# Two fused convolution layers on one core: convolution halves and rows of h put in pairs, relus shared by two engines

## The chip, the core and the metric

The kernel runs on one core of a Trainium2 chip. The metric is the device time of one execution in microseconds (us); lower is better. TensorE (PE) does the matrix products and writes them to eight PSUM banks; ScalarE (ACT) and VectorE (DVE) read these and write to SBUF; GpSimd (POOL) copies and adds within SBUF; SyncE (SP) issues all DMAs.

## What is computed

Input x is 32 images of 16 channels, 256 x 256, float32. Two layers follow one another:

```
y   = conv3x3(x, conv_w)                      # 16 -> 16 channels
h   = relu(w1 . y + b1)                       # 16 -> 128 channels, per pixel
x1  = x + (w2 . h + b2)                       # 128 -> 16
c1  = relu(conv3x3(x1, d1) + e1)              # 16 -> 16
out = conv3x3(c1, d2) + e2 + x1
```

## The kernel before

The images are stacked into four stripes and cut into 129 blocks of 8 picture rows (BLOCKS). Everything of a block is float32 in tiles of [128 partitions, 4, 512]. `rounds` calls `step(n)` 133 times on each engine; a step works on several blocks at different depths, as a software pipeline. The order on each engine is written out by hand, and semaphores tie the engines together.

In a round TensorE goes through eight segments (numbered i = 1 to 8), each followed by one row of h (`hidden(n, i)`, the 16 -> 128 product of hid number m = 8n + i - 8):

1. `update` of block n-2, rows 2 and 3 (128 -> 16)
2. and 3. `conv0_` of block n, halves 0 and 1 (x -> y)
4. `conv2_` of block n-4, half 1
5. `update` of block n-1, rows 0 and 1
6. `conv1_` of block n-2, half 0
7. `conv2_` of block n-3, half 0
8. `conv1_` of block n-2, half 1

A convolution half is 24 float32 matmuls on tiles of 64 x 32 of the array (48 in the profile, two passes each), four or eight at a time side by side. An update segment is 16 matmuls on 128 x 32 tiles (32 in the profile). A row of h is 8 float32r matmuls on 32 x 128 tiles, four with the high part of the weights (mix_hi), four with the low part (mix_lo).

The eight banks are four pairs. A segment writes one pair, `seg_pair(i)` = (1 - i) % 4; the row of h behind it writes the next two, of which ScalarE empties the first by a relu on both banks (line 383) and VectorE the second (line 433). ScalarE also turns y into `ya` and `yb` (lines 388, 392) and does the relu of c1 on the whole pair (`relu_c1`, line 397). VectorE makes `y_low` (y minus its rounded part, line 438), adds the update to x (`add_update`, line 447) and makes the output (`add_x1`, line 455).

`emptied(n, i)` lets PE wait until what segment i wrote has been read. `before_segment` waits for VectorE's relu of the row of h two segments earlier, and `hidden` waits for ScalarE's relu of the row just before:

```
emptied(n, i - 1)
if m > 0:
    pe.wait_ge(relu_act, m)
```

GpSimd waits for all of x1 or of c1 of a block, copies it to `x1_turned` or `c1_turned`, and SyncE then puts parts of other partitions over it with two DMAs (`turn_odd`, lines 159 and 160). Conv1 reads x1_turned and conv2 reads c1_turned. In the trace these are called x_turned and c_turned, and hid rows are named hid.

Of the kernel before, what the change touches and what calls it, by code (L numbers as in the profile page):

```python
# [19 lines left out]
HIDS = 8 * BLOCKS  # L20
HID_RING = 5
# [21 lines left out]
def seg_pair(i):  # L43

    return (1 - i) % 4


def build_program(nc, xs, xr, conv0_w, conv1_w, conv2_w, mix1_w, mix2_w, mix1_b, x1_b, c1_b, out_b,
# [3 lines left out]
    with ExitStack() as ctx:  # L52
# [63 lines left out]
        c1_ready = sem("c1_ready")  # L116
# [84 lines left out]
        def _(pool):  # L201
# [3 lines left out]
            def step(n):  # L205
# [18 lines left out]
        def _(pe):  # L224
# [40 lines left out]
            def update(n, j, pair):  # L265
                pe.wait_ge(relu_act, 8 * n + 2 * j + 2)
                pe.wait_ge(relu_dve, 8 * n + 2 * j + 2)
# [7 lines left out]
            def emptied(n, i):  # L275
# [13 lines left out]
                if i == 5 and exists(n - 1):  # L289
                    pe.wait_ge(x1_ready, 4 * (n - 1) + 2)  # L290
                if i == 6 and exists(n - 2):
                    pe.wait_ge(c1_ready, 2 * (n - 2) + 1)
                if i == 7 and exists(n - 3):
                    pe.wait_ge(out_ready, 2 * (n - 3) + 1)
                if i == 8 and exists(n - 2):
                    pe.wait_ge(c1_ready, 2 * (n - 2) + 2)

            def before_segment(n, i):

                if hids(8 * n + i - 9) > 0:  # L300
                    pe.wait_ge(relu_dve, hids(8 * n + i - 9))
                if 8 * n + i - 10 >= HIDS:
                    emptied(n, i - 4)
                    emptied(n - 1, i)

            def hidden(n, i):
# [6 lines left out]
                emptied(n, i - 1)  # L313
                if m > 0:
                    pe.wait_ge(relu_act, m)
                if n <= LAG and m > 2:
                    pe.wait_ge(relu_dve, m - 2)
                pair = seg_pair(i)
                tile = (ya, yb)[row][b % 2]
                for weights in (mix1_hi, mix1_lo):  # L320
                    for c in range(DUOS):
                        rows = slice(QUAD * c, QUAD * (c + 1))
                        last = nc.tensor.matmul(banks[:, 2 * ((pair + 1 + c // 2) % 4) + c % 2, :], weights[rows, :],  # L323
# [3 lines left out]
            def step(n):  # L327
                if exists(n - 2):
                    before_segment(n, 1)
                    update(n - 2, 2, seg_pair(1))  # L330
                    update(n - 2, 3, seg_pair(1))
                hidden(n, 1)
                if exists(n):
                    before_segment(n, 2)
                    pe.wait_ge(x_loaded[0], 16 * n + 16)
                    conv0_(0, seg_pair(2))
                hidden(n, 2)
                if exists(n):
                    before_segment(n, 3)
                    pe.wait_ge(x_loaded[1], 16 * n + 16)  # L340
                    conv0_(1, seg_pair(3))
                hidden(n, 3)
                if exists(n - 4):
# [19 lines left out]
                hidden(n, 7)  # L363
# [3 lines left out]
                if n == 0:  # L367
                    pe.wait_ge(weights_loaded, 16 * LOADS)
                    pe.wait_ge(mix1_split, 2)
                    pe.wait_ge(cleared, 1)  # L370
# [6 lines left out]
        def _(act):  # L377
            def relu_hidden(n, i):
                m = hid_at(n, i)
                if m is not None:  # L380
                    pair = (seg_pair(i) + 1) % 4
                    act.wait_ge(h_done, m + 1)
                    nc.scalar.activation(hid[m % HID_RING][:, 0:2, :], banks[:, 2 * pair:2 * pair + 2, :], ACT.Relu,  # L383
                                         bias=mix1_bias[:, 0:1]).then_inc(relu_act, 1)
# [194 lines left out]
```

## Time and profile before

| | |
|---|---|
| median of 3 runs | 3790.96 us (3790.89 to 3791.9) |
| the profiled execution | 3789.17 us |
| its span, first to last instruction | 3787.4 us |
| granted TensorE clock, mean | 0.995 |
| TensorE busy | 3738.7 us, 99% |
| VectorE busy | 2282.3 us, 60% |
| ScalarE busy | 1888.8 us, 50% |
| GpSimd busy | 1221.5 us, 32% |

The time of an execution includes little beside its span. Busy time of TensorE counts overlapping matmuls once; a matmul's own duration is longer than the distance to the next group.

### The profile page before, as it was taken

The page shows a single profiled execution, that of the slowest core. Times are in us where ns is not written, and L with a number is a line of the kernel's source. Part 1 is how long each engine was busy: PE and PEld are TensorE (multiplying, and loading weights), DVE is VectorE, ACT ScalarE, POOL GpSimd, SP SyncE. Part 2 cuts the span into 40 slices and gives each one's busy share as a digit, 9 for nine tenths or more (in the row PEclk, how much of TensorE's full clock was granted, in tenths as well). Part 3 has the DMA queues.
Part 4 walks back from the last instruction along what each step waited for, and adds up shares of the span by engine and source line. Part 5 has one row for each costly group of instructions (what it writes and reads, how often), then busy time and mean ns, then how long its engine had stood idle before and what let it go on. Part 6 is the DMA issues. An engine that isn't in the chain of part 4 may idle for free.

```text
span 3787.4 us, 117061 instructions
## 1 busy us (share of the span) xinstructions
PE 3738.7 (99%) x53664; PEld 1173.5 (31%) x53664; DVE 2282.3 (60%) x2068; ACT 1888.8 (50%) x1807; POOL 1221.5 (32%) x521
## 2 busy tenths in 40 slices
PE   6999999999999999999999999999999999999998
PEld 2333333333333333333333333333333333333332
DVE  4666666665666566666666666665666566666664
ACT  3555545554455455445554545554454555445553
POOL 2323333332333233333323333332333233233321
PEclk8999999999999999999999999999999999999999
DMA  6677677667777776777677677767767766777773
GB/s 189 203 226 221 218 214 233 219 211 219 225 222 211 228 220 214 217 228 224 209 222 224 217 214 233 220 210 223 222 220 212 231 218 212 218 227 223 210 223 127
DMA packets 169254, 819.84 MB, mean 216 GB/s; under 512 B 36032, under 2 KB 36672, under 8 KB 102720
## 3 DMA queue, kind: packets, MB, share of 16 engines
q1 hardware_dynamic: 168768, 812.35, 69.4%
q8 instruction: 428, 7.01, 0.8%
q14 instruction: 58, 0.48, 0.0%
HBM read 406.41 MB, written 135.27 MB: 143 GB/s over the span
## 4 chain that ended last, share of the span: by engine, by line
PE 98%; issue 1%; DMA 0%; DVE 0%; SPq 0%; ACT 0%; POOLq 0%; POOL 0%
PE banks L231 56%; PE banks L270 24%; PE banks L323 18%; DMA x_sb<-xs 0%; DVE y_low L438 0%; DMA yb<-y_low 0%; ACT hid L383 0%; SPq L192 0%; ACT ya L388 0%; SPq L155 0%; DVE hid L433 0%; DMA c_turned<-c_sb 0%; POOLq L52 0%; SPq L156 0%; POOL x_turned L209 0%
## 5 line engine op out<-in xcount | busy, mean ns | idle before, releaser
L383 ACT ACTIVATE hid<-banks,mix_bias 128x1024 f32<-128x1024 f32 x1032 | 1150.3, 1115 | 1151.7 <-PE banks L323 1151.7
L433 DVE TENSOR_SCALAR hid<-banks,mix_bias 128x1024 f32<-128x1024 f32 x1032 | 1317.9, 1277 | 482.4 <-PE banks L323 482.3
L231 PE MATMUL banks<-x_sb,conv 64*32 64x510 f32 (+1 forms) x18576 | 1445.4, 594 | 7.9 <-DMA x_sb<-xs 7.9
L270 PE MATMUL banks<-hid,mix 128*32 128x512 f32 x8256 | 942.5, 597 | 0.8 <-DVE hid L433 0.8
L213 POOL TENSOR_SCALAR xr_sb<-xr_sb,x_bias_at 128x1024 f32<-128x1024 f32 x258 | 731.1, 2847 | 458.7 <-DMA xr_sb<-xr 458.7
L218 POOL COPY c_turned<-c_sb 128x2048 f32<-128x2048 f32 x129 | 243.9, 1890 | 1806.0 <-ACT c_sb L397 1806.0
L231 PE MATMUL banks<-c_sb,conv 64*32 64x510 f32 (+1 forms) x6192 | 721.3, 594 | 9.0 <-DMA c_turned<-c_sb 9.0
L231 PE MATMUL banks<-c_turned,conv 64*32 64x510 f32 (+1 forms) x6192 | 721.3, 594 | 0.0
L231 PE MATMUL banks<-x_turned,conv 64*32 64x510 f32 (+1 forms) x6192 | 718.9, 592 | 0.0
L438 DVE TENSOR_TENSOR y_low<-banks,ya 128x1024 fp32r<-128x1024 f32 x258 | 315.9, 1225 | 457.9 <-ACT ya L388 457.9
L447 DVE SCALAR_TENSOR_TENSOR x_sb<-banks,x_keep,xr_sb 128x512 f32<-128x512 f32 x516 | 387.3, 751 | 333.9 <-PE banks L270 325.5
L231 PEld LDWEIGHTS banks<-x_sb,conv 64*32 64x32 f32 x18576 | 394.7, 106 | 389.6 <-issue 386.3
L397 ACT ACTIVATE c_sb<-banks,c_bias_at 128x1024 f32<-128x1024 f32 x258 | 288.0, 1116 | 443.3 <-PE banks L231 443.3
L455 DVE SCALAR_TENSOR_TENSOR out_sb<-banks,out_bias,x_sb 128x1024 f32<-128x1024 f32 x258 | 331.3, 1284 | 218.0 <-PE banks L231 218.0
L270 PEld LDWEIGHTS banks<-hid,mix 128*32 128x32 f32 x8256 | 242.3, 110 | 563.3 <-issue 476.7
L388 ACT CAST ya<-banks 128x1024 fp32r<-128x1024 f32 x258 | 261.7, 1014 | 272.5 <-PE banks L231 272.5
L209 POOL COPY x_turned<-x_sb 128x2048 f32<-128x2048 f32 x129 | 244.5, 1895 | 283.6 <-DVE x_sb L447 283.6
L231 PEld LDWEIGHTS banks<-c_sb,conv 64*32 64x32 f32 x6192 | 189.0, 106 | 391.5 <-issue 345.2
L231 PEld LDWEIGHTS banks<-x_turned,conv 64*32 64x32 f32 x6192 | 188.5, 106 | 378.9 <-issue 378.9
L323 PE MATMUL banks<-ya,mix_hi 32*128 32x512 f32 x2064 | 262.0, 497 | 21.2 <-DMA yb<-y_low 11.9
L392 ACT CAST yb<-ya 128x1024 fp32r<-128x1024 f32 x258 | 269.7, 1045 | 0.1
L323 PE MATMUL banks<-yb,mix_hi 32*128 32x512 f32 x2064 | 261.0, 496 | 5.3 <-ACT hid L383 3.6
(17 smaller groups left out, 1008.8 us busy)
## 6 DMA issues: line engine op xcount, KB each, us to landing
x_sb<-xs SPq DMA_DIRECT2D x258, 1024.0 KB, 8.8
xr_sb<-xr SPq DMA_DIRECT2D x129, 1024.0 KB, 5.3
out<-out_sb SPq DMA_DIRECT2D x258, 512.0 KB, 5.2
ya<-y_low SPq DMA_DIRECT2D x516, 128.0 KB, 3.9
yb<-y_low SPq DMA_DIRECT2D x516, 128.0 KB, 4.2
x_turned<-x_sb SPq DMA_DIRECT2D x257, 256.0 KB, 3.9
c_turned<-c_sb SPq DMA_DIRECT2D x257, 256.0 KB, 2.4
x_turned<-out_sb SPq DMA_DIRECT2D x1, 256.0 KB, 3.6
```

The lines of the kernel that those rows point to most:

```text
L213: nc.gpsimd.tensor_scalar(xr_sb[n % 2][:, k::2, :], xr_sb[n % 2][:, k::2, :], x1_bias_at[:, 2 * n + k:2 * n + k + 1], None, ALU.add).then_ ...
L231: return nc.tensor.matmul(to[:, :, w], weights[rows, tap, :], src[:, :, r], start=(step == 0), stop=(step == 2))
L270: last = nc.tensor.matmul(bank(pair, j % 2, c), mix2[:, row, :], hid[(8 * n + 2 * j + row) % HID_RING][:, c, :], start=(row == 0), stop=(r ...
L323: last = nc.tensor.matmul(banks[:, 2 * ((pair + 1 + c // 2) % 4) + c % 2, :], weights[rows, :], tile[rows, j, :], start=(weights is mix1_h ...
L383: nc.scalar.activation(hid[m % HID_RING][:, 0:2, :], banks[:, 2 * pair:2 * pair + 2, :], ACT.Relu, bias=mix1_bias[:, 0:1]).then_inc(relu_a ...
L388: nc.scalar.copy(ya[n % 2][:, 2 * q:2 * q + 2, :], banks[:, 2 * pair:2 * pair + 2, :]).then_inc(y_hi, 1)
L392: nc.scalar.copy(yb[n % 2][:, 2 * q:2 * q + 2, :], ya[n % 2][:, 2 * q:2 * q + 2, :].bitcast(f32)).then_inc(y_hi_b, 1)
L397: nc.scalar.activation(c1_sb[n % 2][:, 2 * k:2 * k + 2, :], banks[:, 2 * pair:2 * pair + 2, :], ACT.Relu, bias=c1_bias_at[:, bass.ds(2 * n ...
L433: nc.vector.tensor_scalar(hid[m % HID_RING][:, 2:4, :], banks[:, 2 * pair:2 * pair + 2, :], mix1_bias[:, 0:1], 0.0, ALU.add, ALU.max).then ...
L438: nc.vector.tensor_tensor(y_low[:, 2 * q:2 * q + 2, :], banks[:, 2 * pair:2 * pair + 2, :], ya[n % 2][:, 2 * q:2 * q + 2, :].bitcast(f32), ...
L447: nc.vector.scalar_tensor_tensor(x1_sb[n % X1_RING][:, 2 * k + q, :], banks[:, 2 * pair + k, :], x1_keep[:, bass.ds(2 * n + k, 1)], xr_sb[ ...
L455: nc.vector.scalar_tensor_tensor(out_sb[:, 2 * k:2 * k + 2, :], banks[:, 2 * pair:2 * pair + 2, :], out_bias[:, 0:1], x1_sb[n % X1_RING][: ...
```

## The change

TensorE's order becomes: update (1), h1, conv0 (2), h2, conv0 (3), h3, then conv2 (4) and conv1 (5) in a row, h4 and h5 in a row, update (6), h6, then conv2 (7) and conv1 (8) in a row, h7 and h8 in a row. So conv1's first half is now segment 5 and the update of block n-1 is segment 6. ScalarE and VectorE follow the same order.

The bank pairs stand in two tables, for segments and for rows of h. A row of h writes pair HID_PAIR[i] and the one after it.

The relu of c1 is split: ScalarE does the pair's first bank, VectorE its second, each 128 x 512. So is the relu of h4 and h7 (SHARED): each engine does one bank of the first pair and then one of the second, so that an update may start on the first bank (`relus_first`) and ask for the other bank later (`second_bank`). `relus(m)` converts a number of rows of h into a number of relus. `rows_emptied(n, i)` waits for both engines' relus of all rows up to h number i. The ring of hid buffers grows from 5 to 6.

```diff
-HID_RING = 5
+HID_RING = 6
-def seg_pair(i):
-
-    return (1 - i) % 4
+SEG_PAIR = {1: 0, 2: 3, 3: 2, 4: 1, 5: 2, 6: 3, 7: 2, 8: 3}
+HID_PAIR = {1: 1, 2: 0, 3: 3, 4: 3, 5: 1, 6: 0, 7: 0, 8: 2}
+
+SHARED = (4, 7)
+
+
+def relus(m):
+
+    return m + m // 8 * len(SHARED) + sum(m % 8 > i for i in SHARED)
+
+
+def relus_first(m):
+
+    return relus(m) + 1
...
                 if exists(n - 2):
-                    pool.wait_ge(c1_ready, 2 * (n - 2) + 2)
+                    pool.wait_ge(c1_act, 2 * (n - 2) + 2)
+                    pool.wait_ge(c1_dve, 2 * (n - 2) + 2)
...
+            def rows_emptied(n, i):
+
+                if i < 1:
+                    n, i = n - 1, i + 8
+                made = hids(8 * n + i - 7)
+                if made > 0:
+                    pe.wait_ge(relu_act, relus(made))
+                    pe.wait_ge(relu_dve, relus(made))
 
             def before_segment(n, i):
 
-                if hids(8 * n + i - 9) > 0:
-                    pe.wait_ge(relu_dve, hids(8 * n + i - 9))
-                if 8 * n + i - 10 >= HIDS:
-                    emptied(n, i - 4)
-                    emptied(n - 1, i)
...
+                elif i == 1:
+                    if n > 1:
+                        pe.wait_ge(relu_act, relus_first(8 * n - 9))
+                elif i == 2:
+                    rows_emptied(n, 0)
+                elif i == 3:
+                    rows_emptied(n, 1)
+                elif i == 4:
+                    rows_emptied(n, 2)
+                elif i == 5:
+                    emptied(n, 3)
+                elif i == 6:
+                    if n > 0:
+                        pe.wait_ge(relu_act, relus_first(8 * n - 4))
+                elif i == 7:
+                    rows_emptied(n, 5)
+                elif i == 8:
+                    emptied(n, 6)
+
+            def second_bank(n, i):
+
+                if i == 1 and n > 1:
+                    pe.wait_ge(relu_dve, relus_first(8 * n - 9))
+                if i == 6 and n > 0:
+                    pe.wait_ge(relu_dve, relus_first(8 * n - 4))
...
-                emptied(n, i - 1)
-                if m > 0:
-                    pe.wait_ge(relu_act, m)
-                if n <= LAG and m > 2:
-                    pe.wait_ge(relu_dve, m - 2)
-                pair = seg_pair(i)
+                if i == 1:
+                    rows_emptied(n, 0)
+                if i == 2:
+                    rows_emptied(n, 1)
+                    emptied(n, 1)
+                if i == 3:
+                    rows_emptied(n, 2)
+                    emptied(n, 2)
+                if i == 4:
+                    rows_emptied(n, 3)
+                if i == 5:
+                    emptied(n, 4)
+                    emptied(n, 5)
+                    if not exists(n - 2):
+                        emptied(n, 3)
+                if i == 6:
+                    rows_emptied(n, 5)
+                if i == 7:
+                    rows_emptied(n, 6)
+                if i == 8:
+                    emptied(n, 7)
+                    emptied(n, 8)
...
                 if exists(n - 4):
                     before_segment(n, 4)
                     if exists(n - 3):
                         pe.wait_ge(c1_copied, TURN * (n - 2))
-                    conv2_(n - 4, 1, seg_pair(4))
+                    conv2_(n - 4, 1, SEG_PAIR[4])
+                if exists(n - 2):
+                    before_segment(n, 5)
+                    pe.wait_ge(x1_copied, TURN * (n - 1))
+                    conv1_(n - 2, 0, SEG_PAIR[5])
...
                 hidden(n, 4)
+                hidden(n, 5)
                 if exists(n - 1):
-                    before_segment(n, 5)
-                    update(n - 1, 0, seg_pair(5))
-                    update(n - 1, 1, seg_pair(5))
-                hidden(n, 5)
-                if exists(n - 2):
                     before_segment(n, 6)
-                    pe.wait_ge(x1_copied, TURN * (n - 1))
-                    conv1_(n - 2, 0, seg_pair(6))
+                    update(n - 1, 0, SEG_PAIR[6])
+                    second_bank(n, 6)
+                    update(n - 1, 1, SEG_PAIR[6])
                 hidden(n, 6)
                 if exists(n - 3):
                     before_segment(n, 7)
                     pe.wait_ge(c1_copied, TURN * (n - 2))
-                    conv2_(n - 3, 0, seg_pair(7))
+                    conv2_(n - 3, 0, SEG_PAIR[7])
+                if exists(n - 2):
+                    before_segment(n, 8)
+                    conv1_(n - 2, 1, SEG_PAIR[8])
                 hidden(n, 7)
-                if exists(n - 2):
-                    before_segment(n, 8)
-                    conv1_(n - 2, 1, seg_pair(8))
...
                 hidden(n, 8)
...
             def relu_c1(n, k, pair):
                 act.wait_ge(conv1_done, 2 * n + k + 1)
-                nc.scalar.activation(c1_sb[n % 2][:, 2 * k:2 * k + 2, :], banks[:, 2 * pair:2 * pair + 2, :], ACT.Relu,
-                                     bias=c1_bias_at[:, bass.ds(2 * n + k, 1)]).then_inc(c1_ready, 1)
+                nc.scalar.activation(c1_sb[n % 2][:, 2 * k, :], banks[:, 2 * pair, :], ACT.Relu,
+                                     bias=c1_bias_at[:, bass.ds(2 * n + k, 1)]).then_inc(c1_act, 1)
...
+            def relu_c1(n, k, pair):
+                dve.wait_ge(conv1_done, 2 * n + k + 1)
+                nc.vector.tensor_scalar(c1_sb[n % 2][:, 2 * k + 1, :], banks[:, 2 * pair + 1, :],
+                                        c1_bias_at[:, bass.ds(2 * n + k, 1)], 0.0, ALU.add, ALU.max).then_inc(c1_dve, 1)
```

In the new code `emptied(n, 5)` waits for both relus of conv1's half 0 and `emptied(n, 8)` for those of half 1. The relus of h4 and h7 on ScalarE and VectorE loop over the two pairs with one bank each; the other rows of h stay as they were.

## Rows read from the trace of the kernel before

**Rows 1.** The page: span, busy time of each engine (first us, then share and instructions), and the chain that ended last.

```profile
span 3787.4 us, 117061 instructions
...
PE 3738.7 (99%) x53664; PEld 1173.5 (31%) x53664; DVE 2282.3 (60%) x2068; ACT 1888.8 (50%) x1807; POOL 1221.5 (32%) x521
...
PE 98%; issue 1%; DMA 0%; DVE 0%; SPq 0%; ACT 0%; POOLq 0%; POOL 0%
```

**Rows 2.** Timeline of PE in a round: start, duration (us), line, operation, count.

```profile
1802.72 3.64 PE L270 MATMUL banks<-hid,mix 128*32 128x512 f32 x32
...
1817.16 3.64 PE L270 MATMUL banks<-hid,mix 128*32 128x512 f32 x32
1820.74 0.50 PE L323 MATMUL banks<-yb,mix_hi 32*128 32x512 f32 x4
...
1821.40 2.80 PE L231 MATMUL banks<-x_sb,conv 64*32 64x512 f32 x48
1824.13 0.50 PE L323 MATMUL banks<-ya,mix_hi 32*128 32x512 f32 x4
1824.47 0.40 PE L323 MATMUL banks<-ya,mix_lo 32*128 32x512 f32 x4
...
1827.53 0.51 PE L323 MATMUL banks<-yb,mix_hi 32*128 32x512 f32 x4
...
1828.20 0.62 PE L231 MATMUL banks<-c_sb,conv 64*32 64x512 f32 x2
...
1831.60 3.64 PE L270 MATMUL banks<-hid,mix 128*32 128x512 f32 x32
```

**Rows 3.** Timeline of PE at the end of the kernel, two joined halves.

```profile
3761.37 0.62 PE L231 MATMUL banks<-x_turned,conv 64*32 64x510 f32 x2
...
3761.80 0.62 PE L231 MATMUL banks<-c_sb,conv 64*32 64x512 f32 x2
...
3764.37 0.62 PE L231 MATMUL banks<-x_turned,conv 64*32 64x512 f32 x2
```

**Rows 4.** Timeline of VectorE (DVE) in the same round.

```profile
1821.54 1.27 DVE L433 TENSOR_SCALAR hid<-banks,mix_bias 128x1024 f32<-128x1024 f32 x1
1825.36 1.23 DVE L438 TENSOR_TENSOR y_low<-banks,ya 128x1024 fp32r<-128x1024 f32 x1 [2.54 <-ACT ya L388]
1826.50 1.27 DVE L433 TENSOR_SCALAR hid<-banks,mix_bias 128x1024 f32<-128x1024 f32 x1
...
1831.11 1.28 DVE L455 SCALAR_TENSOR_TENSOR out_sb<-banks,out_bias,x_sb 128x1024 f32<-128x1024 f32 x1
```

**Rows 5.** The page's groups: line, operation, shapes, count | busy us, mean ns | idle before.

```profile
L383 ACT ACTIVATE hid<-banks,mix_bias 128x1024 f32<-128x1024 f32 x1032 | 1150.3, 1115 | 1151.7 <-PE banks L323 1151.7
L433 DVE TENSOR_SCALAR hid<-banks,mix_bias 128x1024 f32<-128x1024 f32 x1032 | 1317.9, 1277 | 482.4 <-PE banks L323 482.3
...
L447 DVE SCALAR_TENSOR_TENSOR x_sb<-banks,x_keep,xr_sb 128x512 f32<-128x512 f32 x516 | 387.3, 751 | 333.9 <-PE banks L270 325.5
...
L455 DVE SCALAR_TENSOR_TENSOR out_sb<-banks,out_bias,x_sb 128x1024 f32<-128x1024 f32 x258 | 331.3, 1284 | 218.0 <-PE banks L231 218.0
```

**Rows 6.** Timeline near the start, a row of h that waited.

```profile
50.86 1.11 ACT L383 ACTIVATE hid<-banks,mix_bias 128x1024 f32<-128x1024 f32 x1 [0.89 <-PE banks L323]
...
52.03 0.50 PE L323 MATMUL banks<-yb,mix_hi 32*128 32x512 f32 x4 [1.22 <-ACT hid L383]
...
52.37 0.45 PE L323 MATMUL banks<-yb,mix_lo 32*128 32x512 f32 x4
```

**Rows 7.** Timeline of ScalarE (ACT) in the same round.

```profile
1824.31 1.01 ACT L388 CAST ya<-banks 128x1024 fp32r<-128x1024 f32 x1 [1.67 <-PE banks L231]
1825.22 1.12 ACT L383 ACTIVATE hid<-banks,mix_bias 128x1024 f32<-128x1024 f32 x1
```

**Rows 8.** DMA of x_turned: the issue in that round, and all its landings.

```profile
1824.16 0.59 SPq L160 DMA_DIRECT2D x_turned<-x_sb  x1
...
DMA to landing us min/median/max: 2.3/3.9/6.1
```

More of the change, by code:

```diff
@@ L312, in hidden @@
                     pe.wait_ge(y_copied, Y_COPIES * (b + 1))
-                emptied(n, i - 1)
-                if m > 0:
-                    pe.wait_ge(relu_act, m)
-                if n <= LAG and m > 2:
-                    pe.wait_ge(relu_dve, m - 2)
-                pair = seg_pair(i)
+                if i == 1:
+                    rows_emptied(n, 0)
+                if i == 2:
[18 more added lines that the diff above has]
+                    emptied(n, 8)
+                    if not exists(n - 2):
+                        emptied(n, 2)
+                        emptied(n, 3)
+                        emptied(n, 6)
                 tile = (ya, yb)[row][b % 2]
@@ L322, in hidden @@
                         rows = slice(QUAD * c, QUAD * (c + 1))
-                        last = nc.tensor.matmul(banks[:, 2 * ((pair + 1 + c // 2) % 4) + c % 2, :], weights[rows, :],
+                        last = nc.tensor.matmul(banks[:, 2 * ((HID_PAIR[i] + c // 2) % 4) + c % 2, :], weights[rows, :],
                                                 tile[rows, j, :], start=(weights is mix1_hi), stop=(weights is mix1_lo))
@@ L329, in step @@
                     before_segment(n, 1)
-                    update(n - 2, 2, seg_pair(1))
-                    update(n - 2, 3, seg_pair(1))
+                    update(n - 2, 2, SEG_PAIR[1])
+                    second_bank(n, 1)
+                    update(n - 2, 3, SEG_PAIR[1])
                 hidden(n, 1)
@@ L379, in relu_hidden @@
                 m = hid_at(n, i)
[L380 to L384, printed above, removed]
+                if m is None:
+                    return
+                pairs = (HID_PAIR[i], (HID_PAIR[i] + 1) % 4)
+                act.wait_ge(h_done, m + 1)
+                if i in SHARED:
+                    for at, pair in enumerate(pairs):
+                        nc.scalar.activation(hid[m % HID_RING][:, 2 * at, :], banks[:, 2 * pair, :], ACT.Relu,
+                                             bias=mix1_bias[:, 0:1]).then_inc(relu_act, 1)
+                else:
+                    nc.scalar.activation(hid[m % HID_RING][:, 0:2, :], banks[:, 2 * pairs[0]:2 * pairs[0] + 2, :],
+                                         ACT.Relu, bias=mix1_bias[:, 0:1]).then_inc(relu_act, 1)
             def high(n, q, pair):
@@ L429, in relu_hidden @@
                 m = hid_at(n, i)
-                if m is not None:
-                    pair = (seg_pair(i) + 2) % 4
-                    dve.wait_ge(h_done, m + 1)
-                    nc.vector.tensor_scalar(hid[m % HID_RING][:, 2:4, :], banks[:, 2 * pair:2 * pair + 2, :],
+                if m is None:
+                    return
+                pairs = (HID_PAIR[i], (HID_PAIR[i] + 1) % 4)
+                dve.wait_ge(h_done, m + 1)
+                if i in SHARED:
+                    for at, pair in enumerate(pairs):
+                        nc.vector.tensor_scalar(hid[m % HID_RING][:, 2 * at + 1, :], banks[:, 2 * pair + 1, :],
+                                                mix1_bias[:, 0:1], 0.0, ALU.add, ALU.max).then_inc(relu_dve, 1)
+                else:
+                    nc.vector.tensor_scalar(hid[m % HID_RING][:, 2:4, :], banks[:, 2 * pairs[1]:2 * pairs[1] + 2, :],
                                             mix1_bias[:, 0:1], 0.0, ALU.add, ALU.max).then_inc(relu_dve, 1)
+            def relu_c1(n, k, pair):
+                dve.wait_ge(conv1_done, 2 * n + k + 1)
+                nc.vector.tensor_scalar(c1_sb[n % 2][:, 2 * k + 1, :], banks[:, 2 * pair + 1, :],
+                                        c1_bias_at[:, bass.ds(2 * n + k, 1)], 0.0, ALU.add, ALU.max).then_inc(c1_dve, 1)
             def low(n, q, pair):
```

67 lines of the change are left out of this document (39 added, 28 removed).

## The prediction

> **What bounds the kernel now.** I read the page first [rows 1]: TensorE is busy for 3738.7 of 3787.4 us, VectorE for 60% and ScalarE for 50%. The chain that ended last is 98% TensorE [rows 1]. So the span is TensorE's own sequence, and a wait counts only where TensorE itself stands. The PE timeline of a round then gives the sequence in detail [rows 2]. From one update segment to the next of its kind, 1802.72 to 1831.60, a round takes 28.88 us, and nothing in it waits. It is six convolution halves at 2.73 us (1821.40 to 1824.13), two update segments at 3.57 (1817.16 to 1820.74) and eight rows of h at 0.67 (1820.74 to 1821.40): 16.38 + 7.14 + 5.36 = 28.88. The reader is to see that each of the 16 stretches starts by a change of the shape of tile (64\*32, 32\*128, 128\*32).
>
> The profiled execution took 3789.17 us beside its span of 3787.4. The median of the runs is 3790.96, 1.8 above it, and I add this at the end.
>
> **Gain: two joins of convolution halves a round.** The end of the trace shows such a join already, where no rows of h are left: the last group of conv1 starts at 3761.37, the next half's first at 3761.80, and that half is over after 2.57 us, at 3764.37 [rows 3]. A half between two rows of h takes 2.73 [rows 2]. So each join saves 2.73 - 2.57 = 0.16 us, two of them 0.32 a round. The weights differ across the join and that costs nothing.
>
> **Two joins of rows of h.** In 2.57 us a half sends six groups of two passes, 0.43 each, so one pass over 512 columns takes about 0.21. A row of h is two such passes (mix_hi, mix_lo), 0.43, and yet takes 0.67 [rows 2]. The other 0.24 is what a joined second row could save at the most (an estimate). But the second row may only start once its banks are empty. Its HID_PAIR covers the pair that the convolution half just ahead of the first row wrote: h5 uses pairs 1 and 2, and conv1 half 0 wrote pair 2; h8 uses 2 and 3, and conv1 half 1 wrote 3. So PE's second row waits for the relu of c1 on both engines. I count from the start of the first row of h:
> - VectorE took a half's result up 2.91 us after that half's start (1828.20 to 1831.11), which is 0.18 after the next row of h starts (2.73) [rows 2, 4].
> - The relu of one bank on VectorE, 128x512: no row has it. An operation on 1024 columns of a bank pair takes 1.277 us, the update's add on 512 takes 0.751 [rows 5]. The nearest row is that one, and I take 0.75; the bounds are 0.64 (half of 1.277) and 1.277.
> - From the release to PE's start: ScalarE's relu of 50.86 with 1.11 ends at 51.97, and the next row starts at 52.03 [rows 6]; with VectorE's releases in view I take 0.07.
>
> The second row starts at 0.18 + 0.75 + 0.07 = 1.00, where it started at 0.67 before. A row that waited is not shorter: the one of 52.03 has its second pass 0.34 later, as the undisturbed ones [rows 2, 6]. So nothing of the 0.24 is gained, and 0.33 is lost at each join, 0.66 a round.
>
> ScalarE's bank of c1 is as unmeasured: 1.115 for 1024 columns [rows 5]. By VectorE's proportion, 0.751 to 1.284, a half costs 0.65; the bounds are 0.56 and 1.115. With 0.65 it is ready before VectorE's.
>
> What is late next is the update behind the second row. It waits for ScalarE's first bank of the first row: that row's result is there at 0.79 (h1 starts at 1820.74, VectorE's relu of it at 1821.54, ScalarE's a little sooner [rows 2, 4]). ScalarE starts its next instruction 0.10 before the one ahead ends (1824.31 + 1.01 against 1825.22 [rows 7]), so it is free by 0.18 + 0.65 - 0.10 = 0.73, and the bank is free at 0.79 + 0.65 + 0.07 = 1.51. The second row ends at 1.67. Covered, by 0.16. VectorE's bank is wanted only four groups, 1.7 us, later. The add of x1 for conv2's half ahead of it starts 2.91 after that half's start and lasts 1.28, over long before conv1's half ends.
>
> **A new wait at the third row of h.** Before, h3 waited only for ScalarE's part of h2, as only that bank pair is written again. In the new code rows_emptied(n, 2) asks for both engines, and the two counters cover everything up to h2. VectorE's part is late by its queue: conv0's half ends, ScalarE writes ya (1824.31, 1.01), VectorE then y_low (1825.36, 1.23), and only behind it the relu of h2, which starts at 1826.50 and lasts 1.27, until 1827.77 [rows 4, 7]. The third row of h started at 1827.53 [rows 2]. It would now start at 1827.77 + 0.07 = 1827.84, 0.31 later. None of these instructions, nor their order up to there, is changed, and they all hang on the start of the same conv0 half, so the delay returns in every round. Before, this same relu was wanted only by conv2 at 1828.20, with 0.36 to spare. Behind the waiting row stand conv2 and everything else.
>
> **Edits at no cost.** The sixth buffer of h, and the order of the two engines elsewhere, follow TensorE and are covered: in the new order VectorE's work between two TensorE deadlines is shorter than the stretches (its share is 60% [rows 1]). Without this cover a late relu of h6 or h8 would stall the rows behind it; both have over 1.5 us. GpSimd now waits for two counters for c_turned, which come 0.36 sooner after the convolution's end than the 1.115 relu did. Its wait stands in the same place in its queue and in that of SyncE. Conv1's first half moves ahead: after update (1817.16) it started 18.7 later (2 x 3.57 + 3 x 2.73 + 5 x 0.67), now some 14.0 later (10.37 + 0.31 for h3, 0.67, then 2.60 of conv2). The second DMA of x_turned is issued at 1824.16 and lands 3.9 later, 10.9 after the update's start, with the slowest of all at 13.1 [rows 8]. Covered by 3.1, at worst 0.9.
>
> **Sum.** A round: -0.32 (convolutions) + 0.66 (h behind c1) + 0.31 (h3) = +0.65 us. There are 129 blocks; the rounds at the ends lack a part each, so I count 127: +82.6. At the start of the kernel two rows of h in a row no longer wait for each other, which I put at -3 in all (an estimate: rows of h stood idle there, as the one of 52.03 for 1.22 [rows 6]). +80 on 3789.2 is 3869; with the 1.8 to the median, 3871.
>
> Bounds: a VectorE bank at 0.64 takes 0.11 off each join, -28, so 3843; with 5 to 8 for the h3 delay and the ends, 3835. On the other side small delays of 0.04 to 0.1 at each of three places give +15 to +35, so 3905.
>
> **A rule of the Trainium skill, against this.** [Rows 2, 3] show 0.16 less for a half without a change of tile shape. The Trainium skill, TensorEngine Tiling (Array Packing), section Key Properties, says that a change of tiling mode drains the engine. The trace agrees in kind. By that rule alone four fewer changes a round would make the kernel faster; the sum of it is rival 1. On a bank's price: the Trainium skill, VectorE: DVE Perf Modes, section on the TRN2 errata, gives 120 cycles and one a column from PSUM at 0.96 GHz; that makes 0.66 us for 512 columns (an estimate) and the sum would be 0.18 a round less. It makes 1.19 for 1024, where the trace has 1.277, and the trace's row is used.
>
> **Rivals.**
> 1. *The joins pay* (the other side). Nothing waits at the second row: -0.32 - 0.48 = -0.80 a round, with the h3 delay -0.49; times 127 and the -3 of the ends, 3726; without the h3 delay 3686. For it: the drains are real. Against it: the relu of c1 would have to take 0.31 us or less for no wait at all, and 0.43 for a kernel no slower than before (h5 at 0.68), where half of a 1024 relu alone is 0.56 and 0.64. Chance 0.06.
> 2. *ScalarE's banks are dear.* With a price a for each, its first bank of the first row is free at 0.15 + 2a once a is over 0.71. It decides from a = 0.76, where this passes 1.67. At 0.88, the middle of 0.65 and 1.115, it is 1.91, so +0.24 at two places, 254 times: 3932; at 1.115, 4051. VectorE's bank at its upper bound of 1.277 is the same case: 0.53 more at each join, 4005. For it: ScalarE now issues two instructions where one stood; against it: VectorE's 0.751. Chance 0.09.
> 3. *x_turned comes late* for conv1, now 4.7 us nearer to its DMA. It decides above 7 us to landing (6.1 was the slowest); at 8, 1.0 a round, 4000. Chance 0.03.
> 4. *No change:* waits and joins cancel, at h5 0.68 after h4, or h3 not held and the relus cheap. About 3791. Chance 0.02.
>
> The forecast itself has the other 0.80, with 3835 to 3905 as its range; it leaves out rivals 1 to 4 and is the range I give. Faster by over 0.2% (about what a measurement of this kernel tells from no change): 0.06, within it 0.02, slower 0.92.
>
> **What would show it.** A round of 29.53 us; the second conv half of each pair starting 2.57 to 2.60 after the first; h5 and h8 1.00 after h4 and h7, each with idle time ahead that is released by the relu of c1 on VectorE; h3 3.04 after the start of the conv0 half ahead of it (2.73 before), released by VectorE's relu of h2; the updates not waiting. It is wrong if h5 follows h4 by 0.6, if the updates wait on ScalarE, or if PE waits for a DMA in each round.

## The result and the profile after

The changed kernel takes 3904.65 us (median of 4 runs, 3902.08 to 3909.02); the kernel before, run beside it, took 3790.93. The ratio is 1.0303, with a 95% interval of 1.0286 to 1.0319: slower by 3.0%, or 114 us. The forecast was slower by 80 us, 3871; the measured time stands at the very end of the range (3835 to 3905); as a ratio, 1.0303 is a little past the end, 3905 / 3790.96 = 1.0301. All 34 us between the two have to be accounted for.

The page of the changed kernel answers to [rows 1] and [rows 5]; the profiled execution took 3906.88 us:

```profile
span 3905.1 us, 118222 instructions
...
PE 3726.8 (95%) x53664; PEld 1218.9 (31%) x53664; DVE 2492.3 (64%) x2584; ACT 1804.9 (46%) x2065; POOL 1222.4 (31%) x521
...
PE 91%; DVE 5%; issue 2%; DMA 0%; SPq 0%; ACT 0%; POOL 0%; POOLq 0%
...
L475 ACT ACTIVATE c_sb<-banks,c_bias_at 128x512 f32<-128x512 f32 x258 | 177.6, 689 | 983.9 <-PE banks L245 983.9
...
L522 DVE TENSOR_SCALAR c_sb<-banks,c_bias_at 128x512 f32<-128x512 f32 x258 | 193.7, 751 | 336.3 <-PE banks L245 336.3
...
L514 DVE TENSOR_SCALAR hid<-banks,mix_bias 128x512 f32<-128x512 f32 x516 | 361.3, 742 | 2.4 <-PE banks L393 2.4
...
L458 ACT ACTIVATE hid<-banks,mix_bias 128x512 f32<-128x512 f32 x516 | 327.0, 685 | 3.0 <-PE banks L393 3.0
```

TensorE still does the same 53664 matmul instructions, but its busy share is down from 99% to 95%, and the chain now has 5% of VectorE in it, all of it the relu of c1 at line 522. That relu was not in the chain of before. The new operations have rows now: a bank of 512 columns takes 0.689 us on ScalarE and 0.751 on VectorE for c1, 0.685 and 0.742 for h. I had taken 0.65 and 0.75.

The waits of PE, largest first (us in total, times, longest):

```profile
PE banks L393 <- DVE c_sb L522: 93.1, 255, 0.7
PE banks L393 <- issue: 47.0, 129, 12.1
```

255 waits for VectorE's c1, two a round; 129 named "issue", one a round (the longest of them, 12.1, stands once at the start, where the kernel before waited 11.9 for a DMA). The timeline of a round shows both (times from the span's start, columns as in [rows 2]):

```profile
1799.91 3.64 PE L284 MATMUL banks<-hid,mix 128*32 128x512 f32 x32
1803.48 0.50 PE L393 MATMUL banks<-ya,mix_hi 32*128 32x512 f32 x4
...
1804.14 0.62 PE L245 MATMUL banks<-c_sb,conv 64*32 64x512 f32 x2
...
1806.73 0.60 PE L245 MATMUL banks<-x_turned,conv 64*32 64x512 f32 x2
...
1809.44 0.51 PE L393 MATMUL banks<-yb,mix_hi 32*128 32x512 f32 x4
...
1810.56 0.51 PE L393 MATMUL banks<-ya,mix_hi 32*128 32x512 f32 x4 [0.39 <-DVE c_sb L522]
...
1811.23 3.64 PE L284 MATMUL banks<-hid,mix 128*32 128x512 f32 x32
1814.80 0.51 PE L393 MATMUL banks<-yb,mix_hi 32*128 32x512 f32 x4
...
1818.87 2.80 PE L245 MATMUL banks<-x_sb,conv 64*32 64x512 f32 x48
1821.94 0.51 PE L393 MATMUL banks<-yb,mix_hi 32*128 32x512 f32 x4 [0.27 <-issue]
...
1827.91 0.50 PE L393 MATMUL banks<-ya,mix_hi 32*128 32x512 f32 x4
...
1828.98 0.51 PE L393 MATMUL banks<-yb,mix_hi 32*128 32x512 f32 x4 [0.34 <-DVE c_sb L522]
...
1829.65 3.64 PE L284 MATMUL banks<-hid,mix 128*32 128x512 f32 x32
```

From 1799.91 to 1829.65 (update to update of the same kind) the round is 29.74, and 29.75 in most of the others, where it was 28.88 [rows 2]. The reader is to see four things:
- The joined halves behind h6 (1803.48) run from 1804.14 over 1806.73 to 1809.44: 5.30 for both, where two apart took 5.46. The second starts 2.59 after the first.
- h4 to h5 is 1827.91 to 1828.98, 1.07; h7 to h8 is 1809.44 to 1810.56, 1.12. Forecast for both was 1.00.
- From the second row to the update there is 0.67 in both cases (1810.56 to 1811.23, 1828.98 to 1829.65): the update doesn't wait.
- h3 starts 3.07 after the conv0 half ahead of it (1818.87 to 1821.94). Before it was 2.73, forecast was 3.04.

VectorE in the same stretch:

```profile
1809.62 0.75 DVE L522 TENSOR_SCALAR c_sb<-banks,c_bias_at 128x512 f32<-128x512 f32 x1 [1.28 <-PE banks L245]
...
1819.42 1.23 DVE L527 TENSOR_TENSOR y_low<-banks,ya 128x1024 fp32r<-128x1024 f32 x1 [2.54 <-ACT ya L466]
1820.56 1.28 DVE L517 TENSOR_SCALAR hid<-banks,mix_bias 128x1024 f32<-128x1024 f32 x1
...
1828.09 0.75 DVE L522 TENSOR_SCALAR c_sb<-banks,c_bias_at 128x512 f32<-128x512 f32 x1 [1.28 <-PE banks L245]
```

The relu of h2 ends at 1820.56 + 1.28 = 1821.84, and h3 starts 0.10 later, so I read the row named "issue" as this wait; experiment 1 tests it. The relus of c1 end at 1810.37 and 1828.84, 0.19 and 0.14 ahead of h8 and h5. The forecast had 0.07 for all three.

### The profile page after: what moved, and what is told of

Its sections match the earlier page's. It is cut to its first block, busy times and chain, and to the rows that moved or that the text cites. A ratio compares the mean times of both kernels' runs of the same rounds, so it can differ in the third digit from the quotient of the medians.

```text
span 3905.1 us, 118222 instructions
## 1 busy us (share of the span) xinstructions
PE 3726.8 (95%) x53664; PEld 1218.9 (31%) x53664; DVE 2492.3 (64%) x2584; ACT 1804.9 (46%) x2065; POOL 1222.4 (31%) x521
## 4 chain that ended last, share of the span: by engine, by line
PE 91%; DVE 5%; issue 2%; DMA 0%; SPq 0%; ACT 0%; POOL 0%; POOLq 0%
PE banks L245 54%; PE banks L284 24%; PE banks L393 14%; DVE c_sb L522 5%; DMA x_turned<-x_sb 0%; DMA x_sb<-xs 0%; DVE hid L517 0%; SPq L205 0%; POOL x_turned L222 0%; DVE x_sb L536 0%; DVE y_low L527 0%; ACT ya L466 0%; DMA c_turned<-c_sb 0%; POOLq L64 0%; ACT hid L458 0%
## 5 line engine op out<-in xcount | busy, mean ns | idle before, releaser
L461 ACT ACTIVATE hid<-banks,mix_bias 128x1024 f32<-128x1024 f32 x774 | 864.3, 1117 | 806.1 <-PE banks L393 805.9
L517 DVE TENSOR_SCALAR hid<-banks,mix_bias 128x1024 f32<-128x1024 f32 x774 | 987.0, 1275 | 14.8 <-PE banks L393 14.8
L475 ACT ACTIVATE c_sb<-banks,c_bias_at 128x512 f32<-128x512 f32 x258 | 177.6, 689 | 983.9 <-PE banks L245 983.9
L245 PEld LDWEIGHTS banks<-x_sb,conv 64*32 64x32 f32 x18576 | 423.4, 107 | 392.7 <-issue 388.5
L522 DVE TENSOR_SCALAR c_sb<-banks,c_bias_at 128x512 f32<-128x512 f32 x258 | 193.7, 751 | 336.3 <-PE banks L245 336.3
L514 DVE TENSOR_SCALAR hid<-banks,mix_bias 128x512 f32<-128x512 f32 x516 | 361.3, 742 | 2.4 <-PE banks L393 2.4
L245 PEld LDWEIGHTS banks<-x_turned,conv 64*32 64x32 f32 x6192 | 217.4, 107 | 431.2 <-issue 430.6
L458 ACT ACTIVATE hid<-banks,mix_bias 128x512 f32<-128x512 f32 x516 | 327.0, 685 | 3.0 <-PE banks L393 3.0
```

Source lines behind the costliest of these rows:

```text
L245: return nc.tensor.matmul(to[:, :, w], weights[rows, tap, :], src[:, :, r], start=(step == 0), stop=(step == 2))
L458: nc.scalar.activation(hid[m % HID_RING][:, 2 * at, :], banks[:, 2 * pair, :], ACT.Relu, bias=mix1_bias[:, 0:1]).then_inc(relu_act, 1)
L514: nc.vector.tensor_scalar(hid[m % HID_RING][:, 2 * at + 1, :], banks[:, 2 * pair + 1, :], mix1_bias[:, 0:1], 0.0, ALU.add, ALU.max).then_i ...
L517: nc.vector.tensor_scalar(hid[m % HID_RING][:, 2:4, :], banks[:, 2 * pairs[1]:2 * pairs[1] + 2, :], mix1_bias[:, 0:1], 0.0, ALU.add, ALU.m ...
L522: nc.vector.tensor_scalar(c1_sb[n % 2][:, 2 * k + 1, :], banks[:, 2 * pair + 1, :], c1_bias_at[:, bass.ds(2 * n + k, 1)], 0.0, ALU.add, AL ...
```

## The experiments

"Round" below is the distance between two update segments of the same kind in the steady part of each profile. Each time is a median, and each ratio is against runs of the kernel before on the same chip.

**1. The wait of h3 taken back.**

```diff
                 if i == 3:
-                    rows_emptied(n, 2)
+                    if hids(8 * n - 5) > 0:
+                        pe.wait_ge(relu_act, relus(hids(8 * n - 5)))
                     emptied(n, 2)
```

> The changed kernel, but the third row of h waits for ScalarE's relu of h2 alone, as before the change. My theory: in the changed kernel this row starts 3.07 us after the conv0 half ahead of it, 0.34 more than before, and nothing else holds it. Then the round falls from 29.75 to 29.41 us and the time by 127 x 0.34 = 43 us, to about 3862. Rival: y_low of the same half, or the relu for the banks of conv2, holds the next step anyway and the delay only moves one step on: 3895 to 3905.

Measured: 3858.99 us, ratio 1.0184 (1.0169 to 1.0199), 46 us less; round 29.41. In its PE timeline h3 is back at 2.73:

```profile
1826.75 2.80 PE L245 MATMUL banks<-x_sb,conv 64*32 64x512 f32 x48
1829.48 0.51 PE L394 MATMUL banks<-yb,mix_hi 32*128 32x512 f32 x4
```

The row named "issue" is gone from every round. The delay was there in full and nothing took its place.

**2. The same wait put into the kernel before.**

```diff
                 if n <= LAG and m > 2:
                     pe.wait_ge(relu_dve, m - 2)
+                if i == 3:
+                    pe.wait_ge(relu_dve, m)
```

> The kernel before, with one wait added: the third row of h also waits for VectorE's relu of h2, as the change made it. Theory: the wait costs the same 0.34 us a round in the old order as in the new one, since what it waits for hangs on the conv0 half ahead of it alone: 29.22 us a round, 3791 + 128 x 0.34 = 3834. Rival, that it is a product of the new order or hides behind conv2's own wait for that relu: 3791 to 3800.

Measured: 3839.04 us, 1.0131 (1.0113 to 1.0149); round 29.26, 0.38 more than 28.88:

```profile
1817.07 2.80 PE L231 MATMUL banks<-x_sb,conv 64*32 64x512 f32 x48
1820.19 0.51 PE L325 MATMUL banks<-yb,mix_hi 32*128 32x512 f32 x4 [0.32 <-DVE hid L435]
```

h3 stands 3.12 behind its conv0 half here. One wait alone, in an order that is otherwise as before, makes 50 us (the kernel before took 3789.12 beside it). The 0.04 a round more than in the new order is the price of another kind of wait instruction, which experiment 5 is about: the weight load of h3 starts 0.117 behind the end of VectorE's relu here (1820.158 against 1820.041), and 0.070 in the changed kernel.

**3. One pair undone.** conv2 half 1, h4, conv1 half 0, h5, update again stand one by one, with h5 on pairs 0 and 1; conv2, conv1, h7, h8 stay joined. The waits of PE and the order on the two other engines follow; these lines are left out here.

```diff
-HID_PAIR = {1: 1, 2: 0, 3: 3, 4: 3, 5: 1, 6: 0, 7: 0, 8: 2}
+HID_PAIR = {1: 1, 2: 0, 3: 3, 4: 3, 5: 0, 6: 0, 7: 0, 8: 2}
...
                     conv2_(n - 4, 1, SEG_PAIR[4])
+                hidden(n, 4)
                 if exists(n - 2):
                     before_segment(n, 5)
                     pe.wait_ge(x1_copied, TURN * (n - 1))
                     conv1_(n - 2, 0, SEG_PAIR[5])
...
-                hidden(n, 4)
                 hidden(n, 5)
```

> The changed kernel with one of the two pairs undone: conv2 half 1, h4, conv1 half 0, h5, update. The other pair (conv2, conv1, h7, h8) stays. Theory: the pair as it stands takes 5.30 + 1.07 + 0.67 = 7.04 us, apart it takes 2 x 2.73 + 2 x 0.67 = 6.80. Round 29.75 - 0.24 = 29.51, time about 3875. Rival, that the joins pay and the loss is elsewhere (queues of the engines, h3): the time rises, by up to 0.16 to 0.40 a round, to 3925 to 3955.

Measured: 3880.12 us, 1.0239 (1.0222 to 1.0256), 25 less; round 29.55, so 0.20 came back, where 0.24 was expected. A pair costs more than it saves; the rival had the other sign.

**4. The relus of c1 and h not shared.** First c1 whole on ScalarE (VectorE's part of it, and the waits for that, are left out):

```diff
-                nc.scalar.activation(c1_sb[n % 2][:, 2 * k, :], banks[:, 2 * pair, :], ACT.Relu,
+                nc.scalar.activation(c1_sb[n % 2][:, 2 * k:2 * k + 2, :], banks[:, 2 * pair:2 * pair + 2, :], ACT.Relu,
```

> The changed kernel, but the relu of c1 is not shared: ScalarE does the whole pair, 128x1024, 1.115 us. Theory: the second row of each pair starts at 0.18 + 1.115 + 0.11 = 1.41 after the first, not at 1.07 and 1.12, so +0.34 and +0.29; the update behind it waits for ScalarE's first bank until 1.93 and is covered by 2.08. Round 30.38 us, time about 3985. Rival, that the second row is held by something else than the relu of c1 (out_ready, weights): 3905.

Measured: 3988.79 us, 1.0524 (1.0509 to 1.0540); round 30.43. The second row moves to 1.43 and is now released by ScalarE:

```profile
1802.57 0.51 PE L390 MATMUL banks<-ya,mix_hi 32*128 32x512 f32 x4
...
1804.00 0.51 PE L390 MATMUL banks<-yb,mix_hi 32*128 32x512 f32 x4 [0.70 <-ACT c_sb L472]
...
1804.67 1.91 PE L283 MATMUL banks<-hid,mix 128*32 128x512 f32 x14
```

Then the relus of h4 and h7 not shared:

```diff
-SHARED = (4, 7)
+SHARED = ()
```

> The changed kernel, but the relus of h4 and h7 are not shared by banks: ScalarE does the first pair whole, VectorE the second. Theory: the update behind h5 (h8) then waits for a ScalarE relu of 1.115 that starts 0.79 after h4 (h7): 0.79 + 1.115 + 0.07 = 1.98, where it starts at 1.74 and 1.79 now. +0.24 and +0.19 a round, round 30.18 us, time about 3959. Rival: the update isn't near its wait, and nothing changes: 3905.

Measured: 3950.46 us, 1.0423 (1.0407 to 1.0439); round 30.13. The update now stands 0.84 behind the second row and not 0.67:

```profile
1800.00 0.51 PE L393 MATMUL banks<-ya,mix_hi 32*128 32x512 f32 x4 [0.38 <-DVE c_sb L522]
1800.31 0.43 PE L393 MATMUL banks<-ya,mix_lo 32*128 32x512 f32 x4
1800.84 3.64 PE L284 MATMUL banks<-hid,mix 128*32 128x512 f32 x32
```

And the sharing of c1 alone, in the order of before (PE and GpSimd wait for both counters, and there are six buffers of h):

```diff
-                nc.scalar.activation(c1_sb[n % 2][:, 2 * k:2 * k + 2, :], banks[:, 2 * pair:2 * pair + 2, :], ACT.Relu,
-                                     bias=c1_bias_at[:, bass.ds(2 * n + k, 1)]).then_inc(c1_ready, 1)
+                nc.scalar.activation(c1_sb[n % 2][:, 2 * k, :], banks[:, 2 * pair, :], ACT.Relu,
+                                     bias=c1_bias_at[:, bass.ds(2 * n + k, 1)]).then_inc(c1_act, 1)
...
+            def relu_c1(n, k, pair):
+                dve.wait_ge(conv1_done, 2 * n + k + 1)
+                nc.vector.tensor_scalar(c1_sb[n % 2][:, 2 * k + 1, :], banks[:, 2 * pair + 1, :],
+                                        c1_bias_at[:, bass.ds(2 * n + k, 1)], 0.0, ALU.add, ALU.max).then_inc(c1_dve, 1)
```

> The kernel before with its order and bank pairs, but with the relu of c1 shared by ScalarE and VectorE, a bank each, and six buffers of h. Theory: nothing waits there, so the sharing alone is worth nothing: 28.88 us a round, 3791. Rival: VectorE's added 0.75 us ahead of its relu of h7 and h8 makes PE wait, or GpSimd's later start does: 3800 or more.

Measured: 3788.63 us, 0.9996 (0.9986 to 1.0005); round 28.88. So sharing c1 is worth 84 us and sharing h4 and h7 is worth 46 where the rows of h stand in pairs. Sharing c1 is worth nothing where they don't: it pays for a wait that the pairs brought in. Sharing h4 and h7 in the order of before was not measured.

**5. What a wait costs behind its signal.** The events of PE's sequencer in the changed kernel's trace, counted in ns from the start of the first row (this is a list of single events, in which EVENT_SEMAPHORE is an instruction that only waits):

```
h4/h5   ACT c1 ends  866   DVE c1 ends  930
        EVENT_SEMAPHORE (c1_dve, c1_act)   969 to 1020
        LDWEIGHTS of h5 (out_ready)        1045
h7/h8   ACT c1 ends  867   DVE c1 ends  931
        EVENT_SEMAPHORE (c1_act)           905 to  956
        EVENT_SEMAPHORE (c1_dve, out_ready) 1015 to 1066
        LDWEIGHTS of h8 (y_copied)         1091
```

and before h3 (us from the span's start):

```
DVE relu of h2 ends                          1821.840
EVENT_SEMAPHORE (y_lo, relu_dve)   1820.689 to 1821.886
LDWEIGHTS of h3                              1821.910
```

In all these places the weight load carries one wait itself, and the others stand on instructions ahead of it, one or two on each. At h3 that instruction had begun long before, on y_lo, and sat on its second wait: the weight load came 0.070 behind the signal. At h5 it began only with the signal for VectorE's c1, 0.04 behind it, and took 0.076 more: 0.116. At h8 a first one began with ScalarE's signal and the second 0.11 later, which was past VectorE's: 0.160. To test it, the waits that are long satisfied were moved to the first rows:

```diff
-                if m % 8 == 0:
+                if m % 8 == 0 and not exists(n - 2):
                     pe.wait_ge(y_copied, Y_COPIES * (b + 1))
...
                 if i == 4:
                     rows_emptied(n, 3)
+                    emptied(n, 4)
                 if i == 5:
-                    emptied(n, 4)
                     emptied(n, 5)
...
                 if i == 7:
                     rows_emptied(n, 6)
+                    emptied(n, 7)
+                    if exists(n - 2) and exists(n):
+                        pe.wait_ge(y_copied, Y_COPIES * (n + 1))
                 if i == 8:
-                    emptied(n, 7)
                     emptied(n, 8)
```

> The changed kernel, with the waits for out_ready and for the copies of y, long satisfied, moved from the second row of each pair of h (h5, h8) to the first (h4, h7). Theory: behind the relu of c1 PE works off separate wait instructions, so h5 starts 0.11 and h8 0.16 after VectorE's relu ends where 0.07 was the price at h3. With only the two c1 waits left both should come down to about 0.07: 0.05 and 0.09 less, 0.14 a round, 29.61 us, time about 3887. Rival: the latency is that of VectorE's signal when GpSimd or ScalarE take or give one at once, and the number of waits doesn't matter: 3905.

Measured: 3896.18 us, 1.0281 (1.0266 to 1.0296); round 29.70. h8 came down from 1.12 to 1.08, as the second wait instruction is gone; h5 stayed at 1.08:

```profile
1819.81 0.51 PE L395 MATMUL banks<-ya,mix_hi 32*128 32x512 f32 x4
...
1820.89 0.51 PE L395 MATMUL banks<-yb,mix_hi 32*128 32x512 f32 x4 [0.33 <-DVE c_sb L524]
```

The round lost 0.05, about a third of the 0.14 that I expected. The weight load now carried the wait for ScalarE's c1, and the one for VectorE's stood alone on an instruction, 0.116 behind the signal in both cases. So the two were written the other way round, at h5 as shown and at h8 in the same way:

```diff
-                    pe.wait_ge(c1_act, 2 * (n - 2) + 1)
                     pe.wait_ge(c1_dve, 2 * (n - 2) + 1)
+                    pe.wait_ge(c1_act, 2 * (n - 2) + 1)
```

> As waits_early, with the two remaining waits of h5 and h8 written in the other order (c1_dve, then c1_act). In waits_early the second rows start 1.075 after the first: the wait for VectorE's c1 stands on a separate instruction 0.04 behind the signal, and the weight load starts 0.076 behind that, while it carries itself the wait for ScalarE's c1, long satisfied. Theory: a wait that the weight load itself carries costs 0.07, as at h3, so in this order h5 and h8 start 0.03 to 0.05 sooner, the round is 29.61 to 29.64 us and the time 8 to 11 below waits_early, about 3886. Rival: the start is always 0.11 to 0.12 behind VectorE's signal: 3896, as waits_early.

Measured: 3878.54 us, 1.0230 (1.0215 to 1.0246); round 29.57. Both second rows now start 1.01 after the first:

```profile
1811.90 0.50 PE L395 MATMUL banks<-ya,mix_hi 32*128 32x512 f32 x4
...
1812.91 0.51 PE L395 MATMUL banks<-yb,mix_hi 32*128 32x512 f32 x4 [0.27 <-DVE c_sb L524]
...
1823.12 0.50 PE L395 MATMUL banks<-yb,mix_hi 32*128 32x512 f32 x4
...
1824.13 0.51 PE L395 MATMUL banks<-ya,mix_hi 32*128 32x512 f32 x4 [0.27 <-DVE c_sb L524]
```

The weight loads carry the wait for VectorE's c1 and start 0.054 behind its end. The forecast had 1.00, and the time is 26 us under the changed kernel. The round is 0.13 below that of waits_early, where I had expected 0.06 to 0.09: I had put the load that carries the wait itself at 0.07. The rival (always 0.11 to 0.12 behind the signal) falls.

**6. What the joins would be worth.** The relu of c1 cut to 64 of 512 columns, the rest of c1 stays zero, and so the output is not that of the reference in this and the next two kernels:

```diff
-                nc.scalar.activation(c1_sb[n % 2][:, 2 * k, :], banks[:, 2 * pair, :], ACT.Relu,
+                nc.scalar.activation(c1_sb[n % 2][:, 2 * k, 0:64], banks[:, 2 * pair, 0:64], ACT.Relu,
...
-                nc.vector.tensor_scalar(c1_sb[n % 2][:, 2 * k + 1, :], banks[:, 2 * pair + 1, :],
+                nc.vector.tensor_scalar(c1_sb[n % 2][:, 2 * k + 1, 0:64], banks[:, 2 * pair + 1, 0:64],
```

> The changed kernel, in which the relu of c1 covers 64 of 512 columns of each bank on both engines (the rest of c1 stays zero from a fill at the start, which may add up to 8 us once). Theory: the wait of the second row for c1 is gone and it follows at about 0.54 us, but the update then waits for ScalarE's first bank of h4 or h7, at 0.79 + 0.69 + 0.07 = 1.55 instead of 1.74 and 1.79. Only 0.43 a round comes back: 29.32 us, time 3850 to 3860. Rival: with c1 out of the way the joins pay in full, 28.44 us a round, 3740 to 3750.

Measured: 3843.40 us, 1.0138 (1.0121 to 1.0155); round 29.28. The update became the next wait, as expected:

```profile
1800.80 3.64 PE L287 MATMUL banks<-hid,mix 128*32 128x512 f32 x32 [0.18 <-ACT hid L461]
```

With the shared relus of h4 and h7 cut in the same way (`[:, 2 * at, 0:64]` and `[:, 2 * at + 1, 0:64]`):

> As c1_short, and the shared relus of h4 and h7 also cover 64 of 512 columns (the rest is filled with zero once at the start, up to 16 us). No wait is left at the pairs, only the one at h3. Theory: a pair of h rows takes 0.54 + 0.57 = 1.11 us and the joined halves 5.30, so the round is 28.88 + 0.34 - 2 x 0.16 - 2 x 0.23 = 28.44 us, time 3739 to 3757: the drains that the joins save are worth 0.39 a pair, if nothing waits. Rival: a second row of h in a row takes its 0.67 anyway, 28.9 us a round, about 3800 or more.

Measured: 3795.23 us, 1.0013 (1.0004 to 1.0023); round 28.90. My expectation of 28.44 was wrong, and the rival's 28.9 right. The PE timeline shows why:

```profile
1805.95 0.51 PE L396 MATMUL banks<-ya,mix_hi 32*128 32x512 f32 x4
...
1806.56 0.50 PE L396 MATMUL banks<-yb,mix_hi 32*128 32x512 f32 x4
1806.86 0.43 PE L396 MATMUL banks<-yb,mix_lo 32*128 32x512 f32 x4
1807.22 3.64 PE L287 MATMUL banks<-hid,mix 128*32 128x512 f32 x32
...
1816.76 0.50 PE L396 MATMUL banks<-yb,mix_hi 32*128 32x512 f32 x4
...
1817.51 0.50 PE L396 MATMUL banks<-ya,mix_hi 32*128 32x512 f32 x4
```

The weight load (PEld) of h5:

```profile
1806.52 0.22 PEld L396 LDWEIGHTS banks<-yb,mix_hi 32*128 32x128 f32 x4 [0.28 <-issue]
```

h5 starts 0.61 after h4, sooner than the 0.67 of before, but its weight load came only with the release, 0.57 after h4's start, and then it takes 0.66 itself. h8 still starts 0.75 after h7. Next, no wait is left at the pairs: the relu of c1 reads x1 in place of conv1's banks (conv1's result is unused), on VectorE in the same way, h8's wait goes too, and the relus of h4 and h7 stay cut to 64 columns. The wait of h3 stays:

```diff
-                nc.scalar.activation(c1_sb[n % 2][:, 2 * k, :], banks[:, 2 * pair, :], ACT.Relu,
+                nc.scalar.activation(c1_sb[n % 2][:, 2 * k, :], x1_sb[n % X1_RING][:, 2 * k, :], ACT.Relu,
...
                 if i == 5:
                     emptied(n, 4)
-                    emptied(n, 5)
```

> The changed kernel with no wait at all between the two rows of a pair: the relu of c1 reads x1 from SBUF in place of conv1's banks (conv1's result is left unused), so h5 and h8 need not wait for it; and the shared relus of h4 and h7 cover 64 of 512 columns (the rest is filled with zero once at the start, up to 13 us), so the updates don't wait either. In c1_h_short the second row still waited a little (0.61 and 0.75) and took its full 0.67 behind that, 28.90 us a round. Theory: without any wait the second row's weights are loaded during the first row, it starts at 0.54 and the update 0.57 later, 1.11 for both; round 28.88 + 0.34 - 0.32 - 0.46 = 28.44 us, time 3730 to 3745. Rival: the second row takes 0.67 in any case: about 28.65 to 28.90 us a round, 3760 or more.

Measured: 3744.73 us, 0.9876 (0.9861 to 0.9891); round 28.53:

```profile
1809.66 0.51 PE L394 MATMUL banks<-ya,mix_hi 32*128 32x512 f32 x4
1810.00 0.40 PE L394 MATMUL banks<-ya,mix_lo 32*128 32x512 f32 x4
1810.23 0.40 PE L394 MATMUL banks<-yb,mix_hi 32*128 32x512 f32 x4
1810.46 0.40 PE L394 MATMUL banks<-yb,mix_lo 32*128 32x512 f32 x4
1810.82 3.64 PE L287 MATMUL banks<-hid,mix 128*32 128x512 f32 x32
```

The weight load of h5 here:

```profile
1810.00 0.19 PEld L394 LDWEIGHTS banks<-yb,mix_hi 32*128 32x128 f32 x4
```

It stands 0.34 after h4's start and 0.23 ahead of h5's first matmul (1810.23), under h4's own second pass. So the wait in c1_h_short, short as it was, had kept it from there. Two rows now take 1.16 (0.57 and 0.59) where they took 1.34 before: a free join of h rows is worth 0.18, and not 0.23 to 0.24. The rival's time of c1_h_short came true, but not its reason, that a second row takes 0.67 in any case. With 0.16 for the convolutions a pair would save 0.34, if nothing waited.

**7. All mends together**, with the edits of experiment 1 and both of experiment 5:

```diff
                 if i == 3:
-                    rows_emptied(n, 2)
+                    if hids(8 * n - 5) > 0:
+                        pe.wait_ge(relu_act, relus(hids(8 * n - 5)))
...
-                    pe.wait_ge(c1_act, 2 * (n - 2) + 2)
                     pe.wait_ge(c1_dve, 2 * (n - 2) + 2)
+                    pe.wait_ge(c1_act, 2 * (n - 2) + 2)
```

> All mends together: h3 waits for ScalarE alone, the long satisfied waits stand at the first rows, the c1 waits are swapped. Theory: the round is 29.75 - 0.34 (h3) - 0.05 (as waits_early) - 0.07 (swap) = 29.28 us, time about 3845; what is left over the kernel before is two joins at 0.33 for the relu of c1 less 0.16. Rival: with these waits gone it is at or under the 28.88 of before: 3791 or less.

Measured: 3839.17 us, 1.0126 (1.0109 to 1.0143); round 29.23. That is 65 us under the changed kernel and 48 over the one before. The rest is 2 x (0.34 - 0.16) = 0.36 a round of 28.88: the relu of c1 between the rows of a pair. No version of the pairs that computes the reference was found that beats the kernel before.

## Why the prediction was right and where it was wrong

Right, by its own steps:
- *Convolution halves joined*, -0.16 each: 5.30 for two, where 5.46 were two apart.
- *h5 and h8 wait for the relu of c1*, released by VectorE: 255 such waits. Half a relu at 0.75 was 0.751. The sign and the place of the loss were right; undoing a pair gave 25 us back (experiment 3).
- *h3 waits for VectorE's relu of h2*: +0.34 for the +0.31 of the forecast. Taking it back gave 46 us, and adding it to the kernel before cost 50.
- *The update is covered, by 0.16.* It didn't wait. ScalarE's bank at 0.689 instead of 0.65 ate a part of the cover; with whole relus the wait was there (experiment 4), so rival 2 named the right next edge but not this kernel.
- *x_turned in time*: no wait for a DMA in each round.
- *Rival 1's condition*: the joins do pay when nothing waits, 47 us under before with the delay of h3 still in it (experiment 6). But the forecast's worth of a joined row of h was an upper bound, 0.24; it measured 0.18. In this kernel nothing of it was gained, as forecast.

The step that failed is "From the release to PE's start: [...] I take 0.07", a term of the sum that was mis-sized. The row at 52.03 [rows 6], from which it came, had its wait on the weight load itself. In the second rows of the pairs three and four waits come together. VectorE's stood on an instruction of its own, which at h5 began only with the signal and at h8 came behind another one, so the second row started at 1.07 and 1.12 and not at 1.00. With 0.03 at h3 that is 0.22 a round, and 127 x 0.22 = 28 of the 34 us. Two runs that changed nothing but the place and the order of waits brought h5 and h8 to 1.01 and took 26 us off. The forecast had such delays in its range (0.04 to 0.1 at each of three places, +15 to +35), but not in its sum.

The other 6 us are not settled. They point at the second estimate, "-3 in all" for the ends. The profile of the changed kernel shows the start of it:

```profile
57.91 0.50 PE L393 MATMUL banks<-yb,mix_hi 32*128 32x512 f32 x4 [1.50 <-DVE hid L517]
...
58.45 0.42 PE L393 MATMUL banks<-ya,mix_hi 32*128 32x512 f32 x4
58.69 0.42 PE L393 MATMUL banks<-ya,mix_lo 32*128 32x512 f32 x4
59.44 3.64 PE L284 MATMUL banks<-hid,mix 128*32 128x512 f32 x32 [0.32 <-ACT hid L458]
```

The update of 59.44 is the first of its kind; in the kernel before it was the one of 55.23, so in these two profiles the start lost 4.2 us and didn't gain 3. The two rows of h in a row did follow at 0.54, as meant. What else was late there is not the pairs alone: over the first 60 us the mean granted clock was 0.74 of full speed, with 0.77 before, and the same update stood anywhere from 53.9 (experiment 1) to 59.4 in the profiles of the kernels with this order. The profiled execution of the changed kernel was also 2.2 us above its median, and that of the kernel before 1.8 below. How much of the 4.2 is the change and how much this spread stays open.

## What to carry to other kernels

Where two stretches of one tile shape were put in a row on TensorE, a join saved 0.16 (convolution halves) and, with no wait left, 0.18 us (rows of h). What has to be paid is the time from the end of the last stretch to the release of its PSUM banks. As long as the second row needs the banks of the segment ahead, that time is on the path: the second row came 0.40 later in one pair and 0.45 in the other, against the one gain that was left, 0.16 a pair. The second rows of the changed kernel had no change of shape ahead of them either, and still took 0.67; the gain of 0.18 came only where their weights could be loaded under the first row. A wait that asks for both engines where one of them holds the bank can cost over half of what the whole change could bring at best (46 us of 2 x 0.34 x 127 = 86): ask for each wait which queue its signal is last in. And for a wait on the path, count the waits that stand around it, and let the one that comes last be carried by the matmul.

## What the runs showed of the hardware that I had not expected

- In these kernels the number and the order of waits ahead of a matmul had a price where the last of them was on the path: the weight load starts 0.054 us behind the signal where it carries the wait itself, 0.070 where a wait instruction had begun and sat on this as its second wait, 0.116 where the wait instruction begins with the signal, and 0.160 where it is the second of two such. Over some 254 places the difference was 26 us.
- A second row that waited only a little (it started at 0.61) still took 0.66; one that never waited started at 0.57 and took 0.59. The two kernels are 0.37 us a round apart (28.90 against 28.53), 50 us in the time; of the 0.37, 0.22 is the later start (0.04 at h5, 0.18 at h8) and 0.15 the longer second rows.
